# Graph recurrent layers on one core: the state update as (1-z)n + zh, with the multiply by z on GpSimd

## The chip, the cores and the metric

The kernel runs on one core of a Trainium2 chip. Five engines work side by side: PE (TensorE, the matrix multiplies), DVE (VectorE), ACT (ScalarE), POOL (GpSimd) and SP, which issues the transfers here. The metric is the device time of one execution in microseconds; lower is better.

## The reference

For 32 graphs of 512 nodes with 256 features, the input is normalised, and three layers of a gated recurrent unit over the graph follow; the input is added at the end.

```python
A = (adj != 0).astype(x.dtype)
h = relu(layernorm(x))
for i in range(3):
    m = einsum('bnd,de->bne', h, weight[i])
    aggr = einsum('bst,bsd->btd', A, m)
    h = gru_cell(aggr, h, w_ih, w_hh, b_ih, b_hh)
out = x + h

# gru_cell(inp, h): gi = inp @ w_ih.T + b_ih; gh = h @ w_hh.T + b_hh
#   r = sigmoid(i_r + h_r); z = sigmoid(i_z + h_z); n = tanh(i_n + r * h_n)
#   return (1.0 - z) * n + z * h
```

## The kernel before

The graphs go in 16 pairs. Within a pair the work alternates between the two graphs `m = 0, 1`, layer by layer, so a pair is six items `q = 0..5` with layer `l = q // 2` and graph `m = q % 2`. Pairs 1 to 14 are a hardware loop, the first and the last pair are written out. The state `hT` lies transposed in SBUF in float32, 128 partitions by two chunks of 512 nodes, scaled by 8; each matrix product takes it, and the aggregate, as a float16 high part and a float16 low part. ACT makes the high parts, GpSimd the low parts (DVE those of the aggregate).

Each engine's program is a list written out by hand; semaphores alone tie the lists together, so the order in a list is the order in time on that engine.

PE's list for an item: the aggregate of the graph (`agg_ps`, L1050 and L1052, first half of the features, then the second, which waits for the item before to have read its candidate), then a block for the r gate (`a_ps`), the first half of the hidden candidate (`hn_ps`), a block into `p_ps` that needs the low part of `t1`, the second half of the hidden candidate, the first half of the input candidate (`in_ps`, which needs high and low parts of the aggregate), a block into `b_ps` (u2), one into `a_ps`, a second block into `p_ps`, which waits for DVE's shared sum L798 (`u4_ready`), one into `b_ps` (u3), the second input candidate, and the last z block into `b_ps`. Only half of the nodes' gates are computed in full; `t1`, `t32`, `t4` are differences and sums of states and aggregates by which blocks are shared between the halves of the nodes (`HN = 256` to a half).

DVE's list for an item: `t32_sum` (L744, L747), the low parts of the aggregate (L758 twice), `renew` of the item before (L791), `t4_sum` (L753), then in items 0 and 3 the statistics of a coming graph (L692), in items 4 and 5 the mask of a coming graph (L712), then `shared_sum` (L798), in items 1 and 2 the output sums of the pair before (L721 twice), the gates (L803, L765, L772), `t1_sum` of the next item (L738, which in items 0 and 5 waits for a sum on GpSimd, L420), and `weigh` (L778, then L783, which waits for z).

ACT's list: high parts of the aggregate (L564), of t (L546) and of the renewed state (`state_hi`, L536), normalisation of coming graphs (L523 in items 3 and 4, L529 in items 4 and 5), the sigmoids and tanh, the high part of the next item's `t1` (L541), and last the z gate of the left half (`last_gate`, L557).

GpSimd's list: low parts of t (`t_low`, L438: two, then the state's low part `state_lo`, L426, then the third), then by item `rstd` (L412), `fin_sum` (L462), `ln_lo` (L456), `sum_h0` (L420), and the low part of the next item's t1 (`t1_low`, L432).

SP's list: when both parts of a renewed state are there, two transposing transfers turn them into `nat_hi` and `nat_lo`, which the graph's next aggregate reads, two items on. After the last layer they turn into `fin_hi` and `fin_lo` for the output; the very last graph is turned by PE instead (`turn_out`, L1002). Loads and stores stand between.

Of the kernel before, what the change touches and what calls it, by code (L numbers as in the profile page):

```python
# [30 lines left out]
ALU = mybir.AluOpType  # L31
# [12 lines left out]
def gnn_kernel(nc, x, adj, w_t, wih_t, whh_t, bih, bhh, out):  # L44
# [16 lines left out]
    with ctx:  # L61
# [6 lines left out]
        def sem(name):  # L68
            return ctx.enter_context(nc.semaphore(name))
# [64 lines left out]
        z_sb = sb("z_sb", [P, DC, N], F32)  # L134
        n_sb = sb("n_sb", [P, DC, N], F32)
        pre_sb = n_sb
        dif_sb = r_sb

        t_sb = sb("t_sb", [P, FORMS, DC, HN], F32)
        t_hi = sb("t_hi", [P, FORMS, DC, HN], F16)  # L140
# [98 lines left out]
        n_tanh = sem("n_tanh")  # L239
        gated = sem("gated")  # L240
        pre_ready = sem("pre_ready")
        dif_ready = sem("dif_ready")
        zdif_ready = sem("zdif_ready")
        h_new = sem("h_new")
        h_hi_ready = sem("h_hi_ready")
        h_lo_ready = sem("h_lo_ready")
# [52 lines left out]
        def _(sp):  # L299
# [91 lines left out]
            for m in range(2):  # L391
                store(PAIRS - 1, m)
            for m in range(2):
                sp.wait_ge(stored[m], loads(PAIRS - 1))


        @block.gpsimd
        def _(pool):
# [24 lines left out]
            def state_lo(p, q):  # L423
                l, m = q // 2, q % 2
                pool.wait_ge(h_hi_ready, items(p, q))
                pool.tensor_tensor(hT_lo[m][(l + 1) % 2][:, :, :], hT[m][:, :, :], hT_hi[m][(l + 1) % 2][:, :, :],  # L426
                                   ALU.subtract).then_inc(h_lo_ready, 1)

            def t1_low(p, q):

# [33 lines left out]

            def first_item():
                t_low(0, 0, 1)
                rstd(0, 1)
# [5 lines left out]
                sum_h0(0, 1, True)  # L473
                t1_low(0, 1)

            def item(p, q, first, last):
# [12 lines left out]
                if l == LAYERS - 1 and not last:  # L489
                    ln_lo(p + 1, m)  # L490
                if q == 0:
                    sum_h0(p, 1)
                if q == ITEMS - 1 and not last:
                    sum_h0(p + 1, 0)
                if q < ITEMS - 1 or not last:
                    t1_low(*following(p, q))
                else:
                    fin_sum(p, 0)

            def pair(p, first=False, last=False):  # L500
                for q in range(1 if first else 0, ITEMS):
                    item(p, q, first, last)

            rstd(0, 0)
            ln_lo(0, 0)
            form_low(0, 0)
            sum_h0(0, 0, True)
            form_low(0, 1)
            t1_low(0, 0)
            first_item()  # L510
            pair(0, first=True)
            with pool.Fori(1, PAIRS - 1) as p:
# [5 lines left out]
        def _(act):  # L518
# [78 lines left out]

            def first_item():
                agg_high(0, 0)
                act.wait_ge(b_covered, 1)  # L600
                copy_m1(0, 0)
                t1_high(0, 0)
                t_high(0, 0, 1)
                t_high(0, 0, 2)
                copy_m5(0, 0)
                split_form(0, 2)
                act.wait_ge(s3_ready, 1)
                act.activation(s3_hi[:, :, :], form_sb[:, 3, :, :], ACT.Copy).then_inc(s3_hi_ready, 1)
                t_high(0, 0, 3)
                ln_center(0, 1)  # L610
# [78 lines left out]
        def _(dve):  # L689
# [95 lines left out]
            def renew(p, q):

                l, m = q // 2, q % 2
                dve.wait_ge(zdif_ready, items(p, q))
                if l > 0:
                    dve.wait_ge(h_lo_ready, items(p, q - 2))  # L790
                dve.scalar_tensor_tensor(out=hT[m][:, :, :], in0=n_sb[:, :, :], scalar=H_SCALE, in1=dif_sb[:, :, :],  # L791
                                         op0=ALU.mult, op1=ALU.subtract).then_inc(h_new, 1)

            def shared_sum(p, q):

# [17 lines left out]
                    low_agg(p, q, j)  # L813

            def first_item():
                dve.wait_ge(agg_hi_ready, DC)
                t32_sum(0, 0)
                low_aggs(0, 0)
                ln_offset(0, 1)
# [9 lines left out]
                weigh(0, 0)  # L829
                split_layer_lo(1)  # L830
                dve.wait_ge(t1_lo_ready, 1)
                t1_sum(0, 1)

            def item(p, q, first, last):
                l, m = q // 2, q % 2
# [3 lines left out]
                dve.wait_ge(agg_hi_ready, halves(p, q, DC - 1))  # L839
                t32_sum(p, q)  # L840
                low_aggs(p, q)
                renew(*before(p, q))
                t4_sum(p, q)
                if ahead:
# [76 lines left out]
            for g in range(2):  # L921
# [257 lines left out]
```

## Time and profile before

| | |
|---|---|
| time, median of 3 runs | 1759.69 us (1757.97 to 1759.75) |
| the profiled execution | 1760.34 us, its span 1758.5 us |
| PE busy | 1735.2 us (99%) |
| DVE busy | 1416.9 us (81%) |
| ACT busy | 1163.1 us (66%) |
| POOL busy | 1066.8 us (61%) |

Busy time of an engine is the time with at least one of its instructions under way, an instruction that waits for access to memory included. The span runs from the first to the last instruction in the trace.

### The profile page before, as it was taken

To read this page: it belongs to the slowest core of one execution; us is meant where nothing else is said; L and a number is where in the kernel's file an instruction comes from. 1 tells how busy PE (TensorE), PEld (TensorE's weight loads), DVE (VectorE), ACT (ScalarE), POOL (GpSimd) and SP (SyncE) were. 2 spreads that over 40 slices of the span, in tenths; PEclk is the share of its full clock that TensorE was granted. 3 is DMA by queue.
4 is the path that set the end of the run, shared out by engine and by line. 5 is a ranking of instruction groups with operands and counts; after the bars stand their busy time and mean duration, and the time that the engine had idled before them with its cause. 6 is when DMAs were issued, how large, how long until landed. Compare 5 with 4: busy or idle time off the path is not lost.

```text
span 1758.5 us, 31901 instructions
## 1 busy us (share of the span) xinstructions
PE 1735.2 (99%) x12007; PEld 1179.8 (67%) x12007; DVE 1416.9 (81%) x1919; ACT 1163.1 (66%) x2012; POOL 1066.8 (61%) x626
## 2 busy tenths in 40 slices
PE   8899999999999999999999999999999999999997
PEld 5566666666667666666666666667666666666665
DVE  6788888878787878888878888787878788888776
ACT  5676666766667666676766667666676666757664
POOL 4557566575756656657475665757566566575743
PEclk9999999999999999999999999999999999999999
DMA  4333334342433334333433343434343343333231
GB/s 150 94 87 91 91 65 116 72 108 72 97 83 84 97 86 106 73 83 93 100 91 90 63 118 72 108 72 83 97 85 96 84 108 72 85 91 75 46 79 48
DMA packets 337835, 154.53 MB, mean 88 GB/s; under 512 B 270656, under 2 KB 321088, under 8 KB 337728
## 3 DMA queue, kind: packets, MB, share of 16 engines
q1 hardware_dynamic: 337728, 152.88, 36.3%
q8 instruction: 95, 1.56, 0.4%
q14 instruction: 12, 0.10, 0.0%
HBM read 69.47 MB, written 16.78 MB: 49 GB/s over the span
## 4 chain that ended last, share of the span: by engine, by line
PE 96%; DVE 2%; ACT 1%; issue 0%; DMA 0%; POOL 0%; SPq 0%; DVEq 0%
PE agg_ps L1052 9%; PE agg_ps L1050 9%; PE b_ps L1025 7%; PE b_ps L1029 7%; PE b_ps L1027 7%; PE p_ps L1025 5%; PE p_ps L1027 5%; PE p_ps L1029 5%; PE a_ps L1025 5%; PE a_ps L1029 5%; PE a_ps L1027 5%; PE hn_ps L1009 5%; PE hn_ps L1008 5%; PE hn_ps L1010 5%; PE in_ps L1010 2%; PE in_ps L1009 2%
## 5 line engine op out<-in xcount | busy, mean ns | idle before, releaser
L438 POOL TENSOR_TENSOR t_lo<-t_sb,t_hi 128x512 f16<-128x512 f32 x288 | 437.7, 1534 | 299.4 <-ACT t_hi L546 299.4
L432 POOL TENSOR_TENSOR t_lo<-t_sb,t_hi 128x512 f16<-128x512 f32 x96 | 151.8, 1582 | 336.9 <-ACT t_hi L541 336.9
L1050 PE MATMUL agg_ps<-mask,nat_hi 128*128 128x512 f16 x768 | 291.1, 379 | 1.5 <-issue 1.3
L1052 PE MATMUL agg_ps<-mask,nat_lo 128*128 128x512 f16 x768 | 291.1, 379 | 0.0
L426 POOL TENSOR_TENSOR hT_lo<-hT,hT_hi 128x1024 f16<-128x1024 f32 x95 | 226.0, 2379 | 15.3 <-ACT hT_hi L536 7.2
L803 DVE TENSOR_TENSOR stage<-b_ps,stage 128x512 f32<-128x512 f32 x96 | 66.3, 691 | 202.4 <-PE b_ps L1029 202.4
L546 ACT ACTIVATE t_hi<-t_sb 128x512 f16<-128x512 f32 x288 | 169.3, 619 | 88.2 <-DVE t_sb L747 88.2
L589 ACT ACTIVATE n_sb<-n_sb,bih_sb,gate_unscale 128x512 f32<-128x512 f32 x192 | 145.8, 806 | 78.8 <-DVE n_sb L772 78.8
L783 DVE TENSOR_TENSOR r_sb<-z_sb,r_sb 128x1024 f32<-128x1024 f32 x96 | 167.4, 1744 | 32.4 <-ACT z_sb L557 32.1
L536 ACT ACTIVATE hT_hi<-hT 128x1024 f16<-128x1024 f32 x95 | 100.4, 1057 | 123.8 <-DVE hT L791 123.8
L791 DVE SCALAR_TENSOR_TENSOR hT<-n_sb,r_sb 128x1024 f32<-128x1024 f32 x96 | 178.4, 1858 | 0.0
L557 ACT ACTIVATE z_sb<-stage,bsum,gate_unscale 128x256 f32<-128x256 f32 x192 | 104.9, 593 | 84.5 <-DVE stage L803 84.5
L551 ACT ACTIVATE r_sb<-a_ps,bsum,gate_unscale 128x256 f32<-128x256 f32 x192 | 97.2, 556 | 95.6 <-PE a_ps L1029 95.6
L1008 PE MATMUL hn_ps<-hT_hi,wh_hi 128*128 128x512 f16 x384 | 146.0, 380 | 0.0
L1009 PE MATMUL hn_ps<-hT_lo,wh_hi 128*128 128x512 f16 x384 | 146.0, 380 | 0.0
L1010 PE MATMUL hn_ps<-hT_hi,wh_lo 128*128 128x512 f16 x384 | 145.8, 380 | 0.0
L778 DVE SCALAR_TENSOR_TENSOR r_sb<-n_sb,hT 128x1024 f32<-128x1024 f32 x96 | 118.9, 1239 | 21.7 <-ACT n_sb L589 20.1
L765 DVE SCALAR_TENSOR_TENSOR n_sb<-hn_ps,bhn,r_sb 128x512 f32<-128x512 f32 x192 | 134.4, 741 | 1.2 <-ACT r_sb L551 1.1
L1050 PEld LDWEIGHTS agg_ps<-mask,nat_hi 128*128 128x128 f16 x768 | 75.1, 98 | 82.8 <-issue 1.9
L1052 PEld LDWEIGHTS agg_ps<-mask,nat_lo 128*128 128x128 f16 x768 | 75.1, 98 | 80.2
L758 DVE SCALAR_TENSOR_TENSOR agg_lo<-agg_ps,agg_hi 128x512 f16<-128x512 f32 x192 | 123.0, 681 | 0.0
L551 ACT ACTIVATE r_sb<-p_ps,bsum,gate_unscale 128x256 f32<-128x256 f32 x192 | 97.6, 559 | 21.8 <-PE p_ps L1029 21.8
(150 smaller groups left out, 5155.9 us busy)
## 6 DMA issues: line engine op xcount, KB each, us to landing
adj_in<-adj SPq DMA_DIRECT2D x32, 1024.0 KB, 7.5
x_in<-x SPq DMA_DIRECT2D x32, 512.0 KB, 4.0
x_out<-x SPq DMA_DIRECT2D x32, 512.0 KB, 4.8
out<-x_out SPq DMA_DIRECT2D x32, 512.0 KB, 3.1
nat_hi<-hT_hi SPq DMA_TRANSPOSE x64, 3.1
nat_lo<-hT_lo SPq DMA_TRANSPOSE x64, 3.1
stage<-w_t SPq DMA_DIRECT2D x3, 256.0 KB, 6.1
stage<-wih_t SPq DMA_DIRECT2D x2, 384.0 KB, 4.2
```

The source lines that it names most:

```text
L426: pool.tensor_tensor(hT_lo[m][(l + 1) % 2][:, :, :], hT[m][:, :, :], hT_hi[m][(l + 1) % 2][:, :, :], ALU.subtract).then_inc(h_lo_ready, 1)
L438: pool.tensor_tensor(t_lo[:, k, :, :], t_sb[:, k, :, :], t_hi[:, k, :, :], ALU.subtract).then_inc(t_lo_ready, 1)
L551: act.activation(r_sb[:, j, t * HN:(t + 1) * HN], src[:, j, :], ACT.Sigmoid, bias=bsum[:, j:j + 1], scale=gate_unscale[:, 0:1]).then_inc(d ...
L791: dve.scalar_tensor_tensor(out=hT[m][:, :, :], in0=n_sb[:, :, :], scalar=H_SCALE, in1=dif_sb[:, :, :], op0=ALU.mult, op1=ALU.subtract).the ...
L1008: pe.matmul(dst, w_hi[:, d, :], x_hi[:, d, :], start=d == 0, stop=False)
L1009: pe.matmul(dst, w_hi[:, d, :], x_lo[:, d, :], start=False, stop=False)
L1010: last = pe.matmul(dst, w_lo[:, d, :], x_hi[:, d, :], start=False, stop=d == DC - 1)
L1025: pe.matmul(dst[:, c, :], w_hi[:, d, cols], x_hi[:, d, :], start=start and c == 0 and d == 0, stop=False, skip_group_check=True)
L1027: pe.matmul(dst[:, c, :], w_hi[:, d, cols], x_lo[:, d, :], start=False, stop=False, skip_group_check=True)
L1029: last = pe.matmul(dst[:, c, :], w_lo[:, d, cols], x_hi[:, d, :], start=False, stop=d == DC - 1, skip_group_check=True)
L1050: pe.matmul(agg_ps[:, j, :], nat_hi[m][:, j, c, :], mask[m][:, c, :], start=c == 0, stop=False)
L1052: mm = pe.matmul(agg_ps[:, j, :], nat_lo[m][:, j, c, :], mask[m][:, c, :], start=False, stop=c == SC - 1)
```

## The change

The update is written as -8 (z-1) n + z (8h). GpSimd multiplies the old state by z in place, in two halves (`decay`: right half of the nodes ahead of the next item's `t1_low`, left half behind it). DVE makes (z-1)n and then the new state, two operations in place of three, and both stand behind the low parts of the next item's aggregate. In the last item the update, the turn of the output and the last store go by halves, right half first. In the first item and ahead of it several operations change places on GpSimd, ACT and DVE; `ln_lo(0, 0)` also waits for the scales, and the mask of graph 0 stands ahead of the scales' steps.

```diff
+            def decay(p, q, t):
+                l, m = q // 2, q % 2
+                if t == 1:
+                    pool.wait_ge(z2_sig, halves(p, q, DC - 1))
+                    if l > 0:
+                        pool.wait_ge(h_lo_ready, items(p, q - 2))
+                else:
+                    pool.wait_ge(z1_sig, halves(p, q, DC - 1))
+                cols = slice(t * HN, (t + 1) * HN)
+                pool.tensor_tensor(hT[m][:, :, cols], z_sb[:, :, cols], hT[m][:, :, cols],
+                                   ALU.mult).then_inc(zh_ready, 1)
...
 (GpSimd, item)
+                if q == ITEMS - 1 and last:
+                    fin_sum(p, 0)
+                decay(p, q, 1)
                 if q < ITEMS - 1 or not last:
                     t1_low(*following(p, q))
-                else:
-                    fin_sum(p, 0)
+                decay(p, q, 0)
...
 (GpSimd, start)
             rstd(0, 0)
+            pool.wait_ge(scales_ready, 4)
             ln_lo(0, 0)
+            rstd(0, 1)
             form_low(0, 0)
             sum_h0(0, 0, True)
+            t1_low(0, 0)
             form_low(0, 1)
-            t1_low(0, 0)
...
 (DVE, weigh and renew)
-                dve.scalar_tensor_tensor(out=dif_sb[:, :, :], in0=n_sb[:, :, :], scalar=H_SCALE, in1=hT[m][:, :, :],
-                                         op0=ALU.mult, op1=ALU.subtract).then_inc(dif_ready, 1)
...
-                dve.tensor_tensor(dif_sb[:, :, :], z_sb[:, :, :], dif_sb[:, :, :], ALU.mult).then_inc(zdif_ready, 1)
+                dve.scalar_tensor_tensor(out=zn_sb[:, :, :], in0=z_sb[:, :, :], scalar=1.0, in1=n_sb[:, :, :],
+                                         op0=ALU.subtract, op1=ALU.mult).then_inc(zn_ready, 1)
...
+                dve.wait_ge(zn_ready, items(p, q))
+                dve.wait_ge(zh_ready, 2 * items(p, q))
+                dve.scalar_tensor_tensor(out=hT[m][:, :, :], in0=zn_sb[:, :, :], scalar=-H_SCALE, in1=hT[m][:, :, :],
+                                         op0=ALU.mult, op1=ALU.add).then_inc(h_new, 1)
...
 (DVE, item)
                 t32_sum(p, q)
                 low_aggs(p, q)
+                weigh(*before(p, q))
                 renew(*before(p, q))
                 t4_sum(p, q)
...
-                weigh(p, q)
...
 (DVE, start: make_mask(0) ahead of the copy of wmax_all)
             dve.tensor_scalar(wmax_diag[:, :], ident_f[0:3, 0:3], wmax_row[:, 0:1], None,
                               ALU.mult).then_inc(wmax_diag_ready, 1)
+            dve.wait_ge(adj_loaded[0], 16)
+            make_mask(0)
             dve.wait_ge(wmax_spread, 1)
...
 (the end: DVE's last_update(0, 1), last_update(1, 0); PE and SP by halves)
-                for i in range(2):
+                for n, i in enumerate((1, 0)):
+                    pe.wait_ge(h_new, items(PAIRS - 1, ITEMS - 1) + n)
```

In the start's other lines `first_mean(1)` and `ln_offset(0, 1)` move up on DVE and `split_layer_lo(0)` behind `t1_sum(0, 0)`, on ACT `t1_high(0, 0)` and `ln_center(0, 1)` move up, and the first item's `weigh` goes to its new place with the others.

## Rows read from the trace of the kernel before

**Rows 1.** Windows: stretch, busy us of each engine (instructions), PE clock, DMA share, GB/s.

```profile
24.10:76.00 51.90, 42.08 (x266) 26.24 (x267) 39.85 (x56) 31.83 (x53) 33.07 (x22) 0.93 0.25 72
59.00:63.70 4.70, 4.70 (x18) 2.51 (x19) 4.67 (x7) 2.40 (x5) 2.85 (x2) 0.50 0.00 0
145.00:1700.00 1555.00, 1555.00 (x10827) 1059.23 (x10826) 1266.23 (x1708) 1038.07 (x1802) 957.62 (x552) 1.00 0.37 88
1747.00:1758.50 11.50, 1.97 (x8) 1.56 (x8) 6.58 (x8) 2.27 (x4) 0.00 (x0) 0.63 0.27 91
```

**Rows 2.** Timeline of PE, item 3 of one pair (start us, us, instruction).

```profile
945.47 0.38 PE L1050 MATMUL agg_ps<-mask,nat_hi 128*128 128x512 f16 x1
...
958.04 0.27 PE L1025 MATMUL p_ps<-agg_hi,form_hi 128*128 128x256 f16 x1
...
963.27 0.38 PE L1050 MATMUL agg_ps<-mask,nat_hi 128*128 128x512 f16 x1
```

**Rows 3.** Timeline of DVE, the same item.

```profile
947.25 1.23 DVE L778 SCALAR_TENSOR_TENSOR r_sb<-n_sb,hT 128x1024 f32<-128x1024 f32 x1 [0.39 <-ACT n_sb L589]
...
950.50 0.68 DVE L744 SCALAR_TENSOR_TENSOR t_sb<-agg_ps,hT 128x512 f32<-128x512 f32 x1
...
951.82 1.28 DVE L758 SCALAR_TENSOR_TENSOR agg_lo<-agg_ps,agg_hi 128x512 f16<-128x512 f32 x2
953.01 1.87 DVE L791 SCALAR_TENSOR_TENSOR hT<-n_sb,r_sb 128x1024 f32<-128x1024 f32 x1
...
955.40 1.39 DVE L692 BATCH_NORM_STATS2 ln_st<-x_in 128x6 f32<-128x256 f32 x4
956.99 0.70 DVE L798 TENSOR_TENSOR p_ps<-b_ps,stage 128x512 f32<-128x512 f32 x1 [0.19 <-PE b_ps L1029]
```

**Rows 4.** Timeline of POOL, the same item.

```profile
952.64 3.26 POOL L438 TENSOR_TENSOR t_lo<-t_sb,t_hi 128x512 f16<-128x512 f32 x2 [3.15 <-ACT t_hi L546]
956.05 2.13 POOL L426 TENSOR_TENSOR hT_lo<-hT,hT_hi 128x1024 f16<-128x1024 f32 x1
958.14 1.15 POOL L438 TENSOR_TENSOR t_lo<-t_sb,t_hi 128x512 f16<-128x512 f32 x1
```

**Rows 5.** Timeline of DVE, output sums in item 1 of that pair.

```profile
921.94 3.00 DVE L721 SCALAR_TENSOR_TENSOR x_out<-ln_y,x_out 128x512 f32<-128x512 f32 x2
```

**Rows 6.** Timeline of POOL, beside them.

```profile
922.78 1.60 POOL L438 TENSOR_TENSOR t_lo<-t_sb,t_hi 128x512 f16<-128x512 f32 x1
```

**Rows 7.** Timeline of ACT, the aggregate's high part in items 3 and 0.

```profile
948.54 1.17 ACT L564 ACTIVATE agg_hi<-agg_ps 128x512 f16<-128x512 f32 x2
...
1002.15 1.08 ACT L564 ACTIVATE agg_hi<-agg_ps 128x512 f16<-128x512 f32 x2
```

**Rows 8.** Timeline of DVE, start of the run.

```profile
16.38 2.10 DVE L945 SCALAR_TENSOR_TENSOR bound<-wmax_all 128x1 f32<-128x1 f32 x1
...
22.81 1.22 DVE L712 TENSOR_SCALAR mask<-adj_in 128x2048 f16<-128x2048 int32 x1
```

**Rows 9.** The tile nat_lo: its transposing transfers.

```profile
DMA to landing us min/median/max: 3.0/3.1/4.5
```

**Rows 10.** Timeline of POOL, items 5 and 0.

```profile
997.74 2.14 POOL L420 TENSOR_TENSOR hT<-hT_hi,hT_lo 128x1024 f32<-128x1024 f16 x1
...
1011.54 1.16 POOL L438 TENSOR_TENSOR t_lo<-t_sb,t_hi 128x512 f16<-128x512 f32 x1
...
1015.73 2.13 POOL L420 TENSOR_TENSOR hT<-hT_hi,hT_lo 128x1024 f32<-128x1024 f16 x1
```

**Rows 11.** Timeline of DVE, item 0.

```profile
999.98 0.69 DVE L738 TENSOR_TENSOR t_sb<-hT 128x512 f32<-128x512 f32 x1 [0.31 <-POOL hT L420]
```

**Rows 12.** Timeline of PE, its longest gap at the start, and the end.

```profile
59.00 0.37 PE L1025 MATMUL p_ps<-t_hi,form_hi 128*128 128x256 f16 x1 [4.83 <-POOL t_lo L432]
...
1752.42 1.97 PE L1002 MATMUL hn_ps<-ident_f,hT 128*128 128x128 f32 x8 [5.64 <-DVE hT L791]
```

**Rows 13.** DMA issues, first 30 us.

```profile
adj_in<-adj SPq DMA_DIRECT2D x2, 1024.0 KB, 10.3
```

More of the change, by code:

```diff
@@ L136, in gnn_kernel @@
         pre_sb = n_sb
-        dif_sb = r_sb
+        zn_sb = r_sb
         t_sb = sb("t_sb", [P, FORMS, DC, HN], F32)
@@ L241, in gnn_kernel @@
         pre_ready = sem("pre_ready")
-        dif_ready = sem("dif_ready")
-        zdif_ready = sem("zdif_ready")
+        zn_ready = sem("zn_ready")
+        zh_ready = sem("zh_ready")
         h_new = sem("h_new")
@@ L390, in _ @@
                 pair(p, p == 0, p == PAIRS - 1)
[L391 to L394, printed above, removed]
+            store(PAIRS - 1, 0)
+            for n, i in enumerate((1, 0)):
+                part = slice(i * SC // 2, (i + 1) * SC // 2)
+                sp.wait_ge(out_added, 2 * graphs(PAIRS - 1, 0) + n + 1)
+                sp.dma_start(graph(out, PAIRS - 1, 1)[:, part, :], x_out[1][:, part, :]).then_inc(stored[1], 16)
+            sp.wait_ge(stored[0], loads(PAIRS - 1))
+            sp.wait_ge(stored[1], loads(PAIRS - 1) + 16)
         @block.gpsimd
@@ L466, in first_item @@
                 t_low(0, 0, 1)
-                rstd(0, 1)
                 form_low(0, 2)
@@ L473, in first_item @@
                 sum_h0(0, 1, True)
+                decay(0, 0, 1)
                 t1_low(0, 1)
+                decay(0, 0, 0)
             def item(p, q, first, last):
@@ L599, in first_item @@
                 agg_high(0, 0)
+                t1_high(0, 0)
                 act.wait_ge(b_covered, 1)
                 copy_m1(0, 0)
-                t1_high(0, 0)
+                ln_center(0, 1)
                 t_high(0, 0, 1)
@@ L606, in first_item @@
                 split_form(0, 2)
+                t_high(0, 0, 3)
                 act.wait_ge(s3_ready, 1)
                 act.activation(s3_hi[:, :, :], form_sb[:, 3, :, :], ACT.Copy).then_inc(s3_hi_ready, 1)
-                t_high(0, 0, 3)
-                ln_center(0, 1)
                 ln_hi(0, 1)
@@ L726, in add_turned @@
                 dve.wait_ge(xo_loaded[m], loads(p))
-                for i in range(2):
-                    dve.wait_ge(out_turned, i + 1)
+                for n, i in enumerate((1, 0)):
+                    dve.wait_ge(out_turned, n + 1)
                     part = x_out[m][:, i * SC // 2:(i + 1) * SC // 2, :].rearrange("p c f -> p (c f)")
@@ L774, in weigh @@
             def weigh(p, q):
-                l, m = q // 2, q % 2
                 dve.wait_ge(n_tanh, halves(p, q, DC - 1))
-                dve.scalar_tensor_tensor(out=dif_sb[:, :, :], in0=n_sb[:, :, :], scalar=H_SCALE, in1=hT[m][:, :, :],
-                                         op0=ALU.mult, op1=ALU.subtract).then_inc(dif_ready, 1)
                 dve.wait_ge(z2_sig, halves(p, q, DC - 1))
                 dve.wait_ge(z1_sig, halves(p, q, DC - 1))
-                dve.wait_ge(dif_ready, items(p, q))
@@ L783, in weigh @@
-                dve.tensor_tensor(dif_sb[:, :, :], z_sb[:, :, :], dif_sb[:, :, :], ALU.mult).then_inc(zdif_ready, 1)
+                dve.scalar_tensor_tensor(out=zn_sb[:, :, :], in0=z_sb[:, :, :], scalar=1.0, in1=n_sb[:, :, :],
+                                         op0=ALU.subtract, op1=ALU.mult).then_inc(zn_ready, 1)
             def renew(p, q):
[L787 to L790, printed above, removed]
@@ L791, in renew @@
-                dve.scalar_tensor_tensor(out=hT[m][:, :, :], in0=n_sb[:, :, :], scalar=H_SCALE, in1=dif_sb[:, :, :],
-                                         op0=ALU.mult, op1=ALU.subtract).then_inc(h_new, 1)
+                m = q % 2
+                dve.wait_ge(zn_ready, items(p, q))
+                dve.wait_ge(zh_ready, 2 * items(p, q))
+                dve.scalar_tensor_tensor(out=hT[m][:, :, :], in0=zn_sb[:, :, :], scalar=-H_SCALE, in1=hT[m][:, :, :],
+                                         op0=ALU.mult, op1=ALU.add).then_inc(h_new, 1)
@@ new lines, in last_update @@
+            def last_update(n, t):
+                p, q, cols = PAIRS - 1, ITEMS - 1, slice(t * HN, (t + 1) * HN)
+                if t == 1:
+                    dve.wait_ge(z2_sig, halves(p, q, DC - 1))
+                else:
+                    dve.wait_ge(z1_sig, halves(p, q, DC - 1))
+                dve.scalar_tensor_tensor(out=zn_sb[:, :, cols], in0=z_sb[:, :, cols], scalar=1.0,
+                                         in1=n_sb[:, :, cols], op0=ALU.subtract, op1=ALU.mult).then_inc(zn_ready, 1)
+                dve.wait_ge(zn_ready, items(p, q) + n)
+                dve.wait_ge(zh_ready, 2 * items(p, q) - 1 + n)
+                dve.scalar_tensor_tensor(out=hT[1][:, :, cols], in0=zn_sb[:, :, cols], scalar=-H_SCALE,
+                                         in1=hT[1][:, :, cols], op0=ALU.mult, op1=ALU.add).then_inc(h_new, 1)
@@ L815, in first_item @@
             def first_item():
+                split_layer_lo(0)
                 dve.wait_ge(agg_hi_ready, DC)
@@ L818, in first_item @@
                 low_aggs(0, 0)
-                ln_offset(0, 1)
                 dve.wait_ge(prod_ready, WPRODS)
@@ L828, in first_item @@
                 gates(0, 0)
-                weigh(0, 0)
-                split_layer_lo(1)
                 dve.wait_ge(t1_lo_ready, 1)
                 t1_sum(0, 1)
+                split_layer_lo(1)
             def item(p, q, first, last):
@@ L970, in _ @@
             first_statistics(1)
+            first_mean(1)
             dve.wait_ge(prod_copied, PER_LAYER)
@@ L975, in _ @@
             make_form(0, 1)
-            dve.wait_ge(adj_loaded[0], 16)
-            make_mask(0)
+            ln_offset(0, 1)
             dve.wait_ge(wh_hi_ready, 1)
             dve.tensor_tensor(wh_lo[:, :, :], whh_sb[:, :, :], wh_hi[:, :, :], ALU.subtract).then_inc(wh_lo_ready, 1)
-            split_layer_lo(0)
             t1_sum(0, 0)
-            first_mean(1)
             dve.wait_ge(biases_ready, 2)
@@ L988, in _ @@
             pair(PAIRS - 1, last=True)
-            renew(PAIRS - 1, ITEMS - 1)
+            dve.wait_ge(n_tanh, halves(PAIRS - 1, ITEMS - 1, DC - 1))
+            last_update(0, 1)
+            last_update(1, 0)
             add_turned(PAIRS - 1, 1)
@@ L995, in turn_out @@
             def turn_out(m):
-                for i in range(2):
+                for n, i in enumerate((1, 0)):
+                    pe.wait_ge(h_new, items(PAIRS - 1, ITEMS - 1) + n)
                     for c in range(SC // 2):
@@ L1151, in _ @@
                 pair(p, p == 0, p == PAIRS - 1)
-            pe.wait_ge(h_new, items(PAIRS - 1, ITEMS - 1))
             turn_out(1)
```

## The prediction

> **What bounds the kernel now.** I read the windows first, then PE's timeline at both ends, then one item of the steady part engine by engine. The reader should see three things. From 145 to 1700 us PE is busy for all of 1555.00 us, at full clock [rows 1]; an item takes 963.27 - 945.47 = 17.80 us [rows 2]. So nothing that DVE or GpSimd save there can shorten the run: the middle can only stay or get longer. PE's idle time is at the ends: 51.90 - 42.08 = 9.82 us in the window from 24.1 us, and 11.50 - 1.97 = 9.53 us in the last. And DVE's cover is thin: in the item shown the shared sum L798 ends at 956.99 + 0.70 = 957.69, and PE's second block into p_ps, which waits for it, starts at 958.04 [rows 2, 3]. With about 0.1 us for the semaphore (an estimate) the slack is 0.25 us.
>
> I count an item from its first aggregate matmul, T (945.47), and call the start of L744, the first of the next aggregate's sums, M (today T + 5.03).
>
> **How DVE and GpSimd share.** L791 lasts 1.87 us, its sister L778 1.23 [rows 3]. GpSimd's pair of low parts beside it lasts 3.26 us, one alone 1.15 [rows 4]. They take turns: low part 952.64 to 953.79, L791 to 954.88 (1.09 later), second low part to 955.90 (1.02 later). The two L721 show that the turn passes even between two DVE instructions in a row: they last 3.00 us for some 1.3 us of work, and GpSimd's low part between them 1.60 for 1.15 [rows 5, 6]. The Trainium skill, "SBUF — State Buffer", section "Who interferes with whom", has this as an exclusive lock held for a whole instruction, taken by DVE operations with two SBUF inputs and by GpSimd; these rows agree, and without it the sum would be the faster rival's below. L744 and L758 read PSUM; the second L758 runs beside a low part, and the pair still takes 1.28 us [rows 3, 4].
>
> **The change in a steady item.** DVE loses L778 and L783 from the front of the item and runs the new weighing (same form as L778) and the renewal after L758. L744 is then held by ScalarE's agg_hi, which ends at 948.54 + 1.17 = 949.71 [rows 7]: M' = T + 4.35, 0.68 us earlier than now. Counted from M: the first low part runs from +2.14 to +3.29; the weighing waits for it and ends at +4.38, as L791 does today; the second low part, waiting since +3.29, goes next, to +5.40; the renewal waits for that and ends 1.10 later, at +6.50. Today it ends at +4.38 [rows 3, 4]. So the renewal ends at T + 10.85 in place of T + 9.41, 1.44 us later, although DVE does less work.
>
> What is late next: the sum L753, then in items 0 and 3 the statistics L692, in items 4 and 5 a mask L712, then L798. From the renewal's end to L798's start is 956.99 - 954.88 - 0.19 = 1.92 us, L798 itself 0.70, the semaphore 0.1: the second p_ps block can start at T + 10.85 + 2.72 = T + 13.57; PE is there at 958.04 - 945.47 = T + 12.57. PE waits 1.0 us in items 0 and 3. A mask takes 1.22 us [rows 8] in place of the statistics' 1.39: 0.8 us in items 4 and 5. Items 1 and 2 have neither and keep PE's pace at this place. Direct loss: 2 x 1.0 + 2 x 0.8 = 3.6 us a pair.
>
> The low half of the state ends 3.30 us after the renewal (958.18 - 954.88) [rows 3, 4], at M' + 9.80; its transpose lands 3.1 us after issue, seldom up to 4.5 [rows 9], at T + 17.3. The next aggregate of that graph wants it at T + 17.80: hidden, with 0.4 us left of 1.9.
>
> **The multiplies on GpSimd.** The trace has no multiply there. Below, a price of nothing is excluded, for each multiply reads and writes 128x512; the nearest row is a low part of that size, 1.15 us [rows 4]; above, the 2.13 us of one twice as large, if a float32 result cost double. I use 1.15, for sum_h0 writes float32 and takes 2.14 us for 128x1024 [rows 10]. The Trainium skill, "GPSIMD Engine Reference", section "Performance versus the Vector engine", speaks against the move: it gives a two-input operation 1.96 times DVE's time at 2048 elements, by which L778's 1.23 us would be an estimated 2.4 us for both halves; two rows of 1.15 say 2.3, so the sum stays.
>
> In most items both multiplies fall into GpSimd's idle gaps. The one of the left half waits for ScalarE's last z gate, which is done when agg_hi starts, at T + 3.1 [rows 7]; it ends by T + 4.7, and the instruction queued behind it, the next item's first low part, is due at M' + 2.14 = T + 6.5. The wait for the old low half of the state, which moves from DVE to GpSimd, is for something an item and more in the past. But the multiply of the right half stands in front of t1's low part and meets L738 in two places. In item 5 GpSimd ends sum_h0 at 999.88, 1.0 us into item 0 (T = 945.47 + 3 x 17.80 = 998.87), and DVE's L738 already waits for it [rows 10, 11]. With the late renewal it ends at M' + 6.50 + 4.41 (the third low part's end behind the renewal, 959.29 - 954.88 [rows 3, 4]) + 0.4 (behind the mask) + 4.2 (two operations like sum_h0) = T + 19.9; the item itself lasts 18.6, so this is 1.3 us into item 0. There the multiply of the right half starts before L738 can be woken, and L738 ends at 1.3 + 1.15 + 0.65 = T + 3.1 in place of T + 1.8. ScalarE takes the high part of t1, the last z gate and agg_hi in that order, from L738's end at 1000.67 to 1003.23 today, 2.56 us [rows 7, 11]; with 0.1 for the semaphore M' = T + 5.8. The p_ps block can then start at M' + 9.2 = T + 15.0: 2.4 us lost, 1.4 above the direct loss. Item 0 hands this on: its third low part ends at 5.8 + 10.91 = 16.7, sum_h0 5.16 later (1012.70 to 1017.86 today [rows 10]) at T + 21.9, and the item has become 20.2 long, so this is 1.7 us into item 1; the multiply and L738 follow as before, M' = T + 6.3, and the transposed state lands at M' + 13.0 = T + 19.3, 1.5 us late; the two L721 of that item, in turns with GpSimd, I put at 0.7 more: 2.2. In item 2 the L721 cost 0.4, and item 5 loses 0.3 more because ScalarE's two normalisation passes of item 4 come after the late state. Together 1.4 + 2.2 + 0.4 + 0.3 = 4.3 us a pair on top of 3.6: 7.9.
>
> **The ends.** At the start the change reorders work so that t1, the mask and the normalisation of graph 1 come earlier. The most it can give is the 9.82 us of idle PE and what the clock costs after the longest gap: 4.83 us idle, then 4.70 us at a granted clock of 0.50, the 1.2 GHz level, so 2.35 us lost [rows 1, 12]: 12.2. The least is nothing. The mask of graph 0 now stands in front of the scale chain and waits for a load that lands about 10 us after its issue at 7 us [rows 13], a loss of up to 1.5 us; but the same chain has L945 at 2.10 us for one element a partition [rows 8], behind GpSimd's nat_lo, which now comes later. I set these against each other and take 10. At the end PE waits 5.64 us for three 1.23 us operations [rows 12]; by halves, the first half is ready two half operations sooner, and its transposes and store overlap with the second: 2 us, between 0 and 3.
>
> **Sum.** 14 pairs of the loop x 7.9 = 110.6; the first pair, with the forms of later layers in GpSimd's queue, 8; the last, without statistics or masks, 3.5; the ends -12: +110 us. The profiled execution took 1760.34 us, its span 1758.5; the median is 1759.69. The prediction is 1759.7 + 110 = 1870 us.
>
> **The rivals.**
> *Faster.* The renewal gets the port right behind the weighing, or the low parts no longer meet them: it ends at M' + 2.52 + 2 x 1.23 = M' + 5.0 = T + 9.3, as today, and only the ends count: 1748 us. It decides at 0.25 us: if the renewal comes no later than that against today's T + 9.41, the middle stays whole. For it: DVE has one 1.2 us operation less and 0.7 us of head start. Against: [rows 3, 4, 5, 6], where GpSimd's waiting operation always got the next turn. 0.08.
> *Slower, but only directly.* The multiplies always find room and L738 is not pushed: 14 x 3.6 + 8 for the first and last pairs - 12 = +46, 1806 us. 0.2.
> *Slower still.* The multiply costs 2.13 us, which puts 1.0 us each into items 0 and 1 of 15 pairs, 30 us, or the clock falls behind the 2.4 us gaps (the trace has it fall behind 4.83 us [rows 12]), which costs as much as the gap again, 36 us: some 1900 to 1906 us. 0.1.
> *No change*, losses and gains at the ends just cancelling: 0.02. The forecast: 0.6.
>
> **Range.** The forecast's own steps are good to 0.1 to 0.2 us an item, 92 items: 1845 to 1895. With most of the direct case: 1800 to 1895. This kernel's measurement tells 0.2%, 3.5 us, from no change: faster 0.08, same 0.02, slower 0.90.
>
> **What will show it.** PE's p_ps blocks waiting on DVE's L798 by 0.8 to 1 us in items 0, 3, 4 and 5; the renewal at about 2.1 us, 6.5 us behind L744; L738 in item 0 behind a multiply; GpSimd busy for 192 x 1.15 = 221 us more; PE's gaps before 76 us down to a few. I am wrong if the renewal starts before the second low part, or if PE is still without gaps between 145 and 1700 us.

## The result, and the profile after

The new kernel takes 1875.37 us (median of 4 runs, 1875.03 to 1875.88), the kernel before, run beside it, 1759.72 us (4 runs, 1757.97 to 1761.13): 1.0659 times as long, 95% interval 1.0646 to 1.0671. The forecast was 1870, the range 1800 to 1895. The profiled span is 1873.5 us, 115.0 more than before.

The page of the new kernel, busy time and the chain that ended last:

```profile
PE 1767.8 (94%) x12007; PEld 1176.6 (63%) x12007; DVE 1367.1 (73%) x1825; ACT 1153.8 (62%) x2012; POOL 1259.7 (67%) x818
...
PE 30%; DVE 26%; issue 16%; POOL 13%; ACT 12%; DMA 1%; DVEq 1%; SPq 0%; ACTq 0%; POOLq 0%
```

The same chain in the kernel before:

```profile
PE 96%; DVE 2%; ACT 1%; issue 0%; DMA 0%; POOL 0%; SPq 0%; DVEq 0%
```

PE had nearly all of it; now the work goes round by DVE, GpSimd and ScalarE. DVE is busy 50 us less and the run is 116 us longer. The long window of [rows 1] again, for the new kernel:

```profile
145.00:1700.00 1555.00, 1480.92 (x10097) 985.50 (x10096) 1138.13 (x1521) 959.74 (x1680) 1060.24 (x680) 0.99 0.35 84
```

PE, without a gap there before, is idle for 74.1 us of it. The waits say for what:

```profile
PE p_ps L1058 <- DVE p_ps L829: 81.7, 69, 2.4
...
PEld p_ps L1058 <- DVE p_ps L829: 100.9, 69, 2.6
...
PEld agg_ps L1083 <- DMA nat_lo<-hT_lo: 6.8, 23, 0.3
```

81.7 us in 69 waits of at most 2.4 us, for DVE's shared sum, now L829 (L798 before). The waits for the transposed state (`nat_lo`) are short, 0.3 us at most; what they mean for item 1 comes further down.

Item 3 of pair 8, T = 1007.51 (T and M as in the prediction; M', the start of the aggregate's first sum in the new kernel), DVE, then POOL and PE. L765 is the old L744, L779 the old L758, L800 the weighing, L808 the renewal, L713 the statistics:

```profile
1011.80 0.69 DVE L765 SCALAR_TENSOR_TENSOR t_sb<-agg_ps,hT 128x512 f32<-128x512 f32 x1 [3.23 <-ACT agg_hi L585]
...
1013.14 1.28 DVE L779 SCALAR_TENSOR_TENSOR agg_lo<-agg_ps,agg_hi 128x512 f16<-128x512 f32 x2
1014.34 1.86 DVE L800 SCALAR_TENSOR_TENSOR r_sb<-z_sb,n_sb 128x1024 f32<-128x1024 f32 x1
1016.33 1.97 DVE L808 SCALAR_TENSOR_TENSOR hT<-r_sb,hT 128x1024 f32<-128x1024 f32 x1
...
1018.81 1.39 DVE L713 BATCH_NORM_STATS2 ln_st<-x_in 128x6 f32<-128x256 f32 x4
1020.39 0.70 DVE L829 TENSOR_TENSOR p_ps<-b_ps,stage 128x512 f32<-128x512 f32 x1 [0.19 <-DVE ln_st L713]
```

```profile
1010.64 1.27 POOL L442 TENSOR_TENSOR hT<-z_sb,hT 128x512 f32<-128x512 f32 x1
1013.96 3.25 POOL L454 TENSOR_TENSOR t_lo<-t_sb,t_hi 128x512 f16<-128x512 f32 x2 [2.04 <-ACT t_hi L567]
```

```profile
1007.51 0.39 PE L1083 MATMUL agg_ps<-mask,nat_hi 128*128 128x512 f16 x1
...
1021.15 0.28 PE L1058 MATMUL p_ps<-agg_hi,form_hi 128*128 128x256 f16 x1 [0.89 <-DVE p_ps L829]
```

Beside [rows 3, 4]: M' comes at T + 4.29 (forecast T + 4.35), the weighing lasts 1.86 us and the renewal 1.97 in place of some 1.22 each, since both meet a low part; the renewal ends at 1018.30 = M' + 6.50, as the forecast had it, and PE waits 0.89 us and goes on at T + 13.64 (forecast T + 13.57).

Item 0 of the same pair, T = 949.27: DVE, POOL, PE.

```profile
950.76 1.67 DVE L759 TENSOR_TENSOR t_sb<-hT 128x512 f32<-128x512 f32 x1 [0.68 <-POOL hT L423]
955.01 0.69 DVE L765 SCALAR_TENSOR_TENSOR t_sb<-agg_ps,hT 128x512 f32<-128x512 f32 x1 [2.58 <-ACT agg_hi L585]
```

```profile
948.52 2.13 POOL L423 TENSOR_TENSOR hT<-hT_hi,hT_lo 128x1024 f32<-128x1024 f16 x1
950.61 1.27 POOL L442 TENSOR_TENSOR hT<-z_sb,hT 128x512 f32<-128x512 f32 x1
```

```profile
949.27 0.38 PE L1083 MATMUL agg_ps<-mask,nat_hi 128*128 128x512 f16 x1
...
964.37 0.28 PE L1058 MATMUL p_ps<-agg_hi,form_hi 128*128 128x256 f16 x1 [2.36 <-DVE p_ps L829]
```

sum_h0 (L423) ends 1.38 us into the item, the multiply starts before DVE's t1_sum (L759) is woken, and L759 waits out the multiply and ends at T + 3.16 (forecast T + 3.1; [rows 10, 11] before). M' is T + 5.74 and PE waits 2.36 us.

Mean lengths of the items of pairs 1 to 14, in us, the new kernel and every experiment below (all 17.80 before; from the first aggregate matmul of an item to that of the next):

| kernel | 0 | 1 | 2 | 3 | 4 | 5 | pair |
|---|---|---|---|---|---|---|---|
| new kernel | 21.29 | 18.59 | 18.22 | 18.98 | 18.41 | 19.02 | 114.51 |
| weighing back | 18.39 | 18.41 | 17.80 | 17.80 | 17.80 | 17.80 | 108.01 |
| no multiply | 19.36 | 18.41 | 18.17 | 19.10 | 18.41 | 19.01 | 112.47 |
| two short low parts | 18.23 | 18.02 | 17.81 | 17.80 | 17.80 | 17.80 | 107.47 |
| one short low part | 19.60 | 18.65 | 17.81 | 18.13 | 17.80 | 18.14 | 110.14 |
| multiply behind t1_low | 20.44 | 19.18 | 18.21 | 19.35 | 19.28 | 20.40 | 116.86 |
| ends only | 17.80 | 17.80 | 17.80 | 17.80 | 17.80 | 17.80 | 106.82 |
| weighing back, multiply late | 17.84 | 17.80 | 17.80 | 17.80 | 17.80 | 17.80 | 106.85 |

The new kernel loses 7.69 us a pair, 107.6 over 14 pairs. Pair 1 starts 3.4 us later than before (147.73 against 144.32), and the last pair takes 4.0 more: 107.6 + 3.4 + 4.0 = 115.0.

### The profile page after: what moved, and what is told of

Same layout as the page of the kernel before. It is cut to its first block, busy times and chain, and to the rows that moved or that the text cites. A ratio compares the mean times of both kernels' runs of the same rounds, so it can differ in the third digit from the quotient of the medians.

```text
span 1873.5 us, 32196 instructions
## 1 busy us (share of the span) xinstructions
PE 1767.8 (94%) x12007; PEld 1176.6 (63%) x12007; DVE 1367.1 (73%) x1825; ACT 1153.8 (62%) x2012; POOL 1259.7 (67%) x818
## 4 chain that ended last, share of the span: by engine, by line
PE 30%; DVE 26%; issue 16%; POOL 13%; ACT 12%; DMA 1%; DVEq 1%; SPq 0%; ACTq 0%; POOLq 0%
DVE r_sb L800 5%; POOL t_lo L454 4%; DVE agg_lo L779 3%; PE agg_ps L1083 3%; PE agg_ps L1085 3%; POOL hT_lo L429 3%; PE b_ps L1058 3%; PE b_ps L1062 2%; PE b_ps L1060 2%; ACT n_sb L610 2%; DVE hT L808 2%; DVE ln_st L713 2%; ACT agg_hi L585 2%; PE p_ps L1058 2%; ACT z_sb L578 2%
## 5 line engine op out<-in xcount | busy, mean ns | idle before, releaser
L454 POOL TENSOR_TENSOR t_lo<-t_sb,t_hi 128x512 f16<-128x512 f32 x288 | 438.7, 1538 | 159.7 <-ACT t_hi L567 159.7
L442 POOL TENSOR_TENSOR hT<-z_sb,hT 128x512 f32<-128x512 f32 x192 | 248.5, 1294 | 65.2 <-ACT z_sb L578 65.2
L765 DVE SCALAR_TENSOR_TENSOR t_sb<-agg_ps,hT 128x512 f32<-128x512 f32 x96 | 66.4, 691 | 259.7 <-ACT agg_hi L585 259.7
L448 POOL TENSOR_TENSOR t_lo<-t_sb,t_hi 128x512 f16<-128x512 f32 x96 | 112.7, 1174 | 140.9 <-ACT t_hi L562 140.9
L808 DVE SCALAR_TENSOR_TENSOR hT<-r_sb,hT 128x1024 f32<-128x1024 f32 x95 | 187.9, 1978 | 11.1
L1058 PE MATMUL p_ps<-agg_hi,form_hi 128*128 128x256 f16 x384 | 107.9, 281 | 81.7 <-DVE p_ps L829 81.7
L800 DVE SCALAR_TENSOR_TENSOR r_sb<-z_sb,n_sb 128x1024 f32<-128x1024 f32 x95 | 177.5, 1868 | 0.0
```

Source lines behind the costliest of these rows:

```text
L442: pool.tensor_tensor(hT[m][:, :, cols], z_sb[:, :, cols], hT[m][:, :, cols], ALU.mult).then_inc(zh_ready, 1)
L454: pool.tensor_tensor(t_lo[:, k, :, :], t_sb[:, k, :, :], t_hi[:, k, :, :], ALU.subtract).then_inc(t_lo_ready, 1)
L800: dve.scalar_tensor_tensor(out=zn_sb[:, :, :], in0=z_sb[:, :, :], scalar=1.0, in1=n_sb[:, :, :], op0=ALU.subtract, op1=ALU.mult).then_inc( ...
L808: dve.scalar_tensor_tensor(out=hT[m][:, :, :], in0=zn_sb[:, :, :], scalar=-H_SCALE, in1=hT[m][:, :, :], op0=ALU.mult, op1=ALU.add).then_in ...
L1058: pe.matmul(dst[:, c, :], w_hi[:, d, cols], x_hi[:, d, :], start=start and c == 0 and d == 0, stop=False, skip_group_check=True)
```

## The experiments

The theory: the weighing and the renewal, set against GpSimd's two low parts, take turns with them at the access to SBUF that both engines use (the port, in what follows); the renewal comes late and PE waits for L829; the multiply ahead of t1_sum adds to it in items 0 and 1. Rivals: the multiplies are the loss, or the longer list of DVE ahead of L829, or the edits at the ends.

**Weighing back** at the end of DVE's item:

```diff
                 low_aggs(p, q)
-                weigh(*before(p, q))
                 renew(*before(p, q))
...
                     t1_sum(*following(p, q))
+                    weigh(p, q)
```

> The new kernel with one edit: the weighing goes back to the end of DVE's item, behind the next item's t1_sum; the renewal stays behind the low parts of the aggregate, and the multiplies stay on GpSimd. Theory (two DVE operations with two SBUF inputs set against GpSimd's two low parts make the renewal late): only the renewal is left there, it ends 4.4 us behind the sum L765 as in the kernel before, and the waits on the shared sum fall from 81.7 + 100.9 us to under 30; what is left comes from the multiplies ahead of t1_sum in items 0 and 1 and from turns between the weighing and the multiplies, some 1 to 2 us a pair: 1775 us, between 1760 and 1795. Rival (the 192 multiplies on GpSimd are the loss): they are all still there, so 1850 us or more.

Measured: 1773.96 us, 1.0078 times the time before (1.0061 to 1.0094), inside the theory's 1760 to 1795. All 192 multiplies are there, and 101 of the 116 us are gone. DVE in item 3, T = 953.52:

```profile
956.84 1.27 DVE L800 SCALAR_TENSOR_TENSOR r_sb<-z_sb,n_sb 128x1024 f32<-128x1024 f32 x1 [1.92 <-ACT z_sb L578]
958.03 0.68 DVE L765 SCALAR_TENSOR_TENSOR t_sb<-agg_ps,hT 128x512 f32<-128x512 f32 x1
958.75 1.04 DVE L768 TENSOR_TENSOR t_sb<-t_sb,hT 128x512 f32<-128x512 f32 x1
...
960.91 1.86 DVE L808 SCALAR_TENSOR_TENSOR hT<-r_sb,hT 128x1024 f32<-128x1024 f32 x1
```

DVE waits 1.92 us for z, weighs, and starts L765 at T + 4.51: the weighing lies where DVE waited 3.23 us for L765 in the new kernel. The renewal meets one low part only and ends at 962.77 = T + 9.25. That is 4.74 us behind L765, not the 4.4 expected, for L768 takes 1.04 us beside the left half's multiply. The multiplies as such are not the loss. What is left is 0.59 us in item 0 and 0.61 in item 1.

**No multiply**, the rival's cause taken away and the order kept (each multiply on 2 of 256 columns a chunk, so most of the old state goes into the new one without its factor z):

```diff
-                cols = slice(t * HN, (t + 1) * HN)
+                cols = slice(t * HN, t * HN + 2)
                 pool.tensor_tensor(hT[m][:, :, cols], z_sb[:, :, cols], hT[m][:, :, cols],
```

> The new kernel with each multiply by z cut to 2 columns of 256 (so the old state is left out of the new one unscaled by z in the other columns); every instruction, wait and place stays. Theory: the weighing and the renewal still meet the two low parts, so the renewal still ends 6.5 us behind L765 and the direct loss stays, 3 us a pair in items 3 to 5 as in the new kernel and about 1 us in item 0, while item 0's and item 1's further loss goes: 14 x 4 + 6 for the ends = 1820 us, between 1805 and 1830. Rival (the multiplies are the loss): back to 1760 us, within 10.

Measured: 1840.5 us, 1.0457 (1.0439 to 1.0474): above the 1805 to 1830 of the theory, far from the rival's 1760. Items 3 to 5 keep their loss. I had missed part of what a late renewal does. Item 0 of pair 8, T = 930.88, POOL, DVE and PE:

```profile
930.13 2.13 POOL L423 TENSOR_TENSOR hT<-hT_hi,hT_lo 128x1024 f32<-128x1024 f16 x1
```

```profile
932.36 0.69 DVE L759 TENSOR_TENSOR t_sb<-hT 128x512 f32<-128x512 f32 x1 [0.68 <-POOL hT L423]
935.63 0.69 DVE L765 SCALAR_TENSOR_TENSOR t_sb<-agg_ps,hT 128x512 f32<-128x512 f32 x1 [2.58 <-ACT agg_hi L585]
...
938.17 1.86 DVE L800 SCALAR_TENSOR_TENSOR r_sb<-z_sb,n_sb 128x1024 f32<-128x1024 f32 x1
940.16 1.97 DVE L808 SCALAR_TENSOR_TENSOR hT<-r_sb,hT 128x1024 f32<-128x1024 f32 x1
```

```profile
945.00 0.28 PE L1058 MATMUL p_ps<-agg_hi,form_hi 128*128 128x256 f16 x1 [1.38 <-DVE p_ps L829]
```

sum_h0, itself behind the late state of item 5, ends at T + 1.38 and holds L759; M is T + 4.75, and PE waits 1.38 us where I had 1.0. Items 1 and 2 lose 0.61 and 0.37 with the multiplies cut. So 5.65 of the 7.69 us a pair are there with the late renewal alone, and the multiplies add 2.04 to it.

**Two short low parts**, the port freed and DVE's list kept (the low parts of the first two of an item's sums are cut to 2 of 256 columns a chunk, so the rest holds old values):

```diff
-                t_low(p, q, 1)
-                t_low(p, q, 2)
+                t_low(p, q, 1, 2)
+                t_low(p, q, 2, 2)
```

> The new kernel with GpSimd's first two low parts of t cut to 2 columns of 256 in all items but the first (so the low parts of t1+... and of the second sum are stale there); DVE's list, the multiplies and every wait stay. Theory (the turns on the port): nothing is left to take turns with, so the weighing and the renewal run in about 1.2 us each, the renewal ends about 4.6 us behind L765, and PE's waits in items 3 to 5 are gone; the multiplies ahead of t1_sum in items 0 and 1 leave under 1 us a pair: 1770 us, between 1758 and 1785. Rival (it is DVE's longer list between the low parts and the shared sum that costs, or the multiplies, and not the port): no change from 1875 us, or under 30 us of it.

Measured: 1765.12 us, 1.0028 (1.0018 to 1.0037). DVE and POOL in item 3, T = 949.22:

```profile
953.50 0.69 DVE L765 SCALAR_TENSOR_TENSOR t_sb<-agg_ps,hT 128x512 f32<-128x512 f32 x1 [2.89 <-ACT agg_hi L585]
...
956.04 1.22 DVE L800 SCALAR_TENSOR_TENSOR r_sb<-z_sb,n_sb 128x1024 f32<-128x1024 f32 x1
957.38 1.23 DVE L808 SCALAR_TENSOR_TENSOR hT<-r_sb,hT 128x1024 f32<-128x1024 f32 x1
```

```profile
955.66 0.20 POOL L454 TENSOR_TENSOR t_lo<-t_sb,t_hi 128x4 f16<-128x4 f32 x1 [1.70 <-ACT t_hi L567]
956.18 1.13 POOL L454 TENSOR_TENSOR t_lo<-t_sb,t_hi 128x4 f16<-128x4 f32 x1 [0.32 <-ACT t_hi L567]
```

The weighing and the renewal take 1.22 and 1.23 us, the renewal ends at 958.61 = T + 9.39, as in the kernel before (T + 9.41), and PE has no wait in items 2 to 5. Now GpSimd is the one that waits: its first short low part takes 0.20 us, the second, of the same size but beside the weighing, 1.13, and it ends 0.06 us behind it. DVE's list is the new one and every multiply is there: neither is the loss. The renewal ends 5.11 us behind L765; the 4.6 I wrote was a slip, since the low parts of the aggregate alone end 2.62 behind it.

**One short low part**, only the second:

```diff
-                t_low(p, q, 2)
+                t_low(p, q, 2, 2)
```

> The new kernel with only the second of GpSimd's two low parts cut to 2 columns of 256 in all items but the first. Theory (whole instructions take turns): the weighing still waits for the first low part and ends 4.4 us behind L765, the renewal follows at once and ends 5.6 to 5.8 us behind L765, between the 4.6 of no low parts and the 6.5 of two; items 3 to 5 lose under 0.3 us each, items 0 and 1 some 2 us together: 1785 us, between 1772 and 1800. Rival (not turns, but a slowdown in proportion to the work that runs beside): the weighing and the renewal share what is left, the renewal ends at about 5.5 us, but the weighing at well under 4.4.

Measured: 1807.98 us, 1.0269 (1.0252 to 1.0285), above the 1772 to 1800. DVE and POOL in item 3, T = 972.62:

```profile
976.91 0.69 DVE L765 SCALAR_TENSOR_TENSOR t_sb<-agg_ps,hT 128x512 f32<-128x512 f32 x1 [2.89 <-ACT agg_hi L585]
...
979.44 1.87 DVE L800 SCALAR_TENSOR_TENSOR r_sb<-z_sb,n_sb 128x1024 f32<-128x1024 f32 x1
981.44 1.23 DVE L808 SCALAR_TENSOR_TENSOR hT<-r_sb,hT 128x1024 f32<-128x1024 f32 x1
```

```profile
979.07 1.16 POOL L454 TENSOR_TENSOR t_lo<-t_sb,t_hi 128x512 f16<-128x512 f32 x1 [1.71 <-ACT t_hi L567]
...
980.18 1.19 POOL L454 TENSOR_TENSOR t_lo<-t_sb,t_hi 128x4 f16<-128x4 f32 x1
```

The weighing waits whole (1.87 us) and ends 4.40 us behind L765, the renewal not at all (1.23) and ends 5.76 behind it. With none, one and two low parts the renewal ends 5.11, 5.76 and 6.50 us behind L765: about 0.7 for each. The rival, sharing in proportion, does not fit GpSimd's rows: the whole low part lasts 1.16 us, as it does alone, though the weighing stands against it for the last 0.79; the short one takes 1.19 us for the 0.20 above, and ends 0.06 us behind the weighing. The sizes were missed: items 0 and 1 lose 2.65 us together, not 2, and items 3 and 5 0.33 and 0.34, not under 0.3.

**Multiply behind t1_low** in every item:

```diff
-                decay(p, q, 1)
                 if q < ITEMS - 1 or not last:
                     t1_low(*following(p, q))
+                decay(p, q, 1)
                 decay(p, q, 0)
```

> The new kernel with one edit: the multiply of the right half goes behind the next item's t1 low part, beside the one of the left half. Theory (that multiply stands ahead of t1_sum in items 0 and 1 and delays agg_hi): item 0 falls from 21.29 us to about 18.8, items 0 and 1 together lose 1 to 2 us in place of 4.3, items 3 to 5 keep their 3 us: 1875 - 14 x 2.6 = 1839 us, between 1825 and 1850. Rival (the place of the multiply doesn't matter, item 0 is long because of the late renewal alone): 1870 to 1880 us.

Measured: 1907.15 us, 1.0833 (1.0815 to 1.0851): 32 us slower than the new kernel, and neither side had it. DVE and POOL in item 4, T = 1042.11:

```profile
1046.39 0.69 DVE L765 SCALAR_TENSOR_TENSOR t_sb<-agg_ps,hT 128x512 f32<-128x512 f32 x1 [2.61 <-ACT agg_hi L585]
1047.11 1.57 DVE L768 TENSOR_TENSOR t_sb<-t_sb,hT 128x512 f32<-128x512 f32 x1
...
1049.80 1.86 DVE L800 SCALAR_TENSOR_TENSOR r_sb<-z_sb,n_sb 128x1024 f32<-128x1024 f32 x1
1051.79 1.97 DVE L808 SCALAR_TENSOR_TENSOR hT<-r_sb,hT 128x1024 f32<-128x1024 f32 x1
```

```profile
1045.63 2.50 POOL L442 TENSOR_TENSOR hT<-z_sb,hT 128x512 f32<-128x512 f32 x2
```

I had looked only at the low part queued behind the multiplies. They now run back to back from 1045.63 to 1048.13 and meet L768, a DVE sum of two SBUF tensors: 1.57 us in place of 0.69. So the renewal ends 7.37 us behind L765, 0.87 later than in the new kernel, and item 4 is 0.87 longer. L768 takes 1.12 to 1.60 us in the other items too. Item 0 does gain the place of the multiply, L765 starting at T + 4.76 in place of T + 5.74, and gives 0.9 of it back there; item 5 takes 19.9 us in ten pairs and, with a fall of the clock (see the end), 21.6 in four. The same mechanism, at a third place: moving a GpSimd instruction moves the turn to whichever DVE instruction is then due.

**Ends only**: the new start and the last item by halves, with the old update in its old place.

```diff
-                weigh(*before(p, q))
                 renew(*before(p, q))
...
                     t1_sum(*following(p, q))
+                    weigh(p, q)
...
-                decay(p, q, 1)
...
-                decay(p, q, 0)
```

(`weigh` and `renew` are those of the kernel before; only the last item's product and renewal go by halves.)

> The new kernel's edits of the first item, of what stands ahead of it, and of the last item by halves, with the update of the kernel before: three DVE operations in the old places, no multiply on GpSimd. Theory (the loss is the new update alone; the ends gain, but less than the 12 us of the forecast): every item of pairs 1 to 14 is back at 17.80 us, and the ends give 2 to 6 us: 1756 us, between 1753 and 1758. By the forecast's own term, 12 us less than before, 1748 us. Rival (the ends themselves cost, as the new kernel's first pair, 3.4 us late, could be read): 1761 us or more.

Measured: 1756.87 us, 0.9984 (0.9975 to 0.9993), inside the theory's 1753 to 1758. Pair 1 starts at 141.32, 3.0 us earlier than before, and the last pair is 1.5 us shorter. The ends gain 4.5 us of span between one execution of each kernel, 2.9 us between the medians, about a third of the 12 forecast, and cost nothing.

**Weighing back, multiply late**: the weighing at the end of the item, and the right multiply behind t1_low in items 0 and 5 alone.

```diff
-                decay(p, q, 1)
+                late = q in (0, ITEMS - 1) and not last
+                if not late:
+                    decay(p, q, 1)
                 if q < ITEMS - 1 or not last:
                     t1_low(*following(p, q))
+                if late:
+                    decay(p, q, 1)
                 decay(p, q, 0)
```

> The new kernel with the weighing back at the end of DVE's item, and in items 0 and 5 (and the very first item) the multiply of the right half behind the next item's t1 low part. Theory (with the weighing back, what is left, 0.59 us in item 0 and 0.61 in item 1 of each pair, is the multiply ahead of t1_sum): t1_sum comes 1.2 us earlier in items 0 and 1; in exchange the multiplies take turns with the weighing and the sum L768 there, 0 to 0.3 us an item: 1762 us, between 1755 and 1768. Rival (the multiplies' place doesn't matter, the turns with the weighing are the rest): 1774 us, within 3.

Measured: 1757.02 us, 0.9986 (0.9976 to 0.9995), at the theory's low side. DVE in item 0, T = 891.45 (L763 is L759, L769 is L765):

```profile
892.39 0.69 DVE L763 TENSOR_TENSOR t_sb<-hT 128x512 f32<-128x512 f32 x1
...
895.98 0.68 DVE L769 SCALAR_TENSOR_TENSOR t_sb<-agg_ps,hT 128x512 f32<-128x512 f32 x1
```

t1_sum takes 0.69 us in place of the 1.68 of the first experiment, L769 starts at T + 4.53 there in place of T + 5.51, and the loop is back at 17.80 us an item. With GpSimd's multiplies and one DVE operation less, placed so that they miss each other, the loop is no faster than with the three old operations: PE was its bound. This kernel and the ends-only one are the fastest of the study: 0.15% below the kernel before, with 1 outside their intervals, and 6.3% below the new kernel.

## Why the prediction held, and where it missed

The bound: right. PE had no slack, and the loop could only get longer; the ends-only kernel, with the loop untouched, is 2.9 us faster and no more.

The turns on the port: right, and shown by taking either side away: the weighing moved off (1774 us) or the low parts shortened (1765 us) gives nearly all back. The Trainium skill, "SBUF — State Buffer", section "Who interferes with whom", calls the port pair that the two engines share an exclusive lock and says that issue order decides who blocks; the short low part that takes 1.13 us behind the weighing, and 0.20 ahead of it, agrees.

The direct waits in items 3, 4 and 5: losses of 1.18, 0.61 and 1.22 us, forecast 1.0, 0.8 and 1.1. Together 3.0 against 2.9.

Item 0: a wait of 2.36 us, forecast 2.4, by the very chain. The mean item is 3.49 us longer, because the clock added to it in 8 of the 14 pairs (below).

Item 1 is the step that missed: 2.2 us forecast, 0.79 measured, 1.60 in the pairs without the clock's fall. In pair 2 (T = 282.61) M' is T + 5.89, where I had T + 6.3 (the steps written there add up to T + 6.2). PE at L829, the issue of the low half's transfer, its time to landing in us, and PE's first weight load of item 2:

```profile
296.26 0.28 PE L1058 MATMUL p_ps<-agg_hi,form_hi 128*128 128x256 f16 x1 [0.91 <-DVE p_ps L829]
```

```profile
298.81 1.23 SPq L331 DMA_TRANSPOSE nat_lo<-hT_lo  x1
```

```profile
nat_lo<-hT_lo SPq DMA_TRANSPOSE x1, 3.2
```

```profile
302.01 0.10 PEld L1083 LDWEIGHTS agg_ps<-mask,nat_hi 128*128 128x128 f16 x1 [0.32 <-DMA nat_lo<-hT_lo]
```

The transposed state lands 3.2 us after its issue, at about T + 19.4, as forecast (T + 19.3), and PE loads its first weights of item 2 right behind it, at T + 19.40. PE's wait for it is only 0.32 us because PE had been held up before, 0.91 us at L829, at a place where I had item 1 keep PE's pace. So the 6.8 us of waits on `nat_lo` in the whole run are not what the late state costs: in each of the 14 pairs this wait is the last one ahead of item 2, and it sets the end of item 1. What failed is the 0.7 us that I added for the two L721. They take turns with GpSimd's low part of the state, which lasts 2.54 us there in place of 2.13; that is already in the landing, and it made no further loss in this item.

The means of items 0 and 1, 3.49 + 0.79 = 4.28 for a forecast of 4.6, fit better than their parts, and some of that is luck: the fall of the clock, which the forecast did not count on, made item 0 longer and item 1 shorter.

The split was wrong by its headings. I had 3.6 us a pair of direct loss and 4.3 from the multiplies. The no-multiply kernel shows 5.65 and 2.04: sum_h0 comes late in item 0, and items 1 and 2 lose time, by the late renewal alone, and I had booked that with the multiplies. The "only directly" rival at 1806 us was therefore priced too low; the kernel that has only the direct loss takes 1840.5.

The multiply lasts 1.27 us where nothing meets it, not 1.15 (248.5 us over 192, a mean of 1.294). The Trainium skill, "GPSIMD Engine Reference", section "Performance versus the Vector engine", has 1.96 times DVE's time for an add; here two halves take 2.54 us against DVE's 1.22 for an operation on the same 128x1024, 2.08 times. GpSimd is busy 192.9 us more, forecast 221: the multiplies take 248.5 us, but the low parts of t1 last 1.17 us on average, where they lasted 1.58 before.

The ends: -12 forecast, -4.5 measured (start -3.0 for -10, tail -1.5 for -2). PE begins 0.7 us sooner in the ends-only kernel, 1.7 in the new one, but it then waits for the low part of the weights (L1011) and for GpSimd's low part of t1; in the new kernel:

```profile
29.36 0.27 PE L1058 MATMUL a_ps<-hT_hi,wh_hi 128*128 128x256 f16 x1 [3.06 <-DVE wh_lo L1011]
```

```profile
55.23 0.27 PE L1058 MATMUL p_ps<-t_hi,form_hi 128*128 128x256 f16 x1 [3.02 <-POOL t_lo L448]
```

PE's gaps in the first two items fall from 9.8 to 8.5 us (the ends-only kernel), not to nothing. Beside the ends-only kernel the first pair's loss is 6.4 us, forecast 8, the last one's 5.4, forecast 3.5. So the sum, +110 against +115.0, is a loop 3 us below its forecast, ends 7.5 short of theirs, and a first and last pair that come out together: errors of both signs.

## What to carry to other kernels

An instruction taken from DVE was worth nothing here while PE was the bound, and a DVE operation with two SBUF inputs cost 0.6 to 1.0 us more wherever a GpSimd instruction stood against it: when moving work, write down for each stretch which GpSimd instructions run there, and move it into a stretch where DVE waits anyway. Then follow a late result through every engine that takes it up again, here GpSimd's sum_h0 and the transposed state: 4.7 of the 7.7 us a pair fell in items 0 to 2. And price a wait by what ends last: PE waited 0.3 us for a state that landed 1.6 us late. Moving one GpSimd instruction to spare one DVE instruction can hit the next.

## What the runs showed of the hardware

In the new kernel the granted clock fell at the end of a gap of PE of 2.36 us, in 8 of 14 pairs; behind the same gap of the next pair, which ends at 1078.9, it did not. Two windows of 2 us of the new kernel, each 2 us behind its gap, in pairs 8 and 9 (stretch, busy us of each engine, PE clock, DMA share, GB/s):

```profile
966.40:968.40 2.00, 2.00 (x11) 1.45 (x10) 0.00 (x0) 0.82 (x2) 2.00 (x2) 0.50 0.96 202
...
1080.90:1082.90 2.00, 2.00 (x15) 1.22 (x13) 1.16 (x2) 0.98 (x3) 2.00 (x2) 1.00 1.05 136
```

0.50 is the 1.2 GHz level. With the multiply behind t1_low it fell behind a gap of 1.94 us in item 5 in 4 of 14 pairs, and in the no-multiply kernel, where the gap is 1.38 us, in none.

In the new kernel item 0 then takes 22.0 us in place of 20.34, and item 1 takes 17.97 in place of 19.40 without any wait on L829: while PE is slow, DVE and GpSimd go on, and in both kinds of pair item 2 starts when the transposed state has landed. The two items together take 39.98 and 39.74 us, so 1.67 us at the lower clock cost 0.24. What PE loses at the lower clock it would mostly have lost a little later, waiting; my rival, which put 36 us on this, had left that out.
